# Streams kept in on-chip memory between stages, and the first queries and keys loaded inside the projections' stages

## The diff under test

Two tiles h and n stay in SBUF from the first stage to the last, and every stage reads and writes them in place; the stores, the waits for them and the loads are gone, also the encoder's output through DRAM and the stored halves of the last attention. Weights of att0p, encode, attep, ret and att1p are loaded during an earlier stage. At the end of each projections' stage SyncE waits for the parts to be stored and then issues the loads of the queries and keys of the first 2 units (att0, att1), 12 transfers a unit, ahead of the barrier; for the experts' attention it does so for 3 units (36 transfers) in the middle of the stage, behind the third expert's values. The key loads of ScalarE's queue are gone. In norm1 and norm4 the sums are loaded first. The queries and keys lie in the tile that the recurrent weights take later.

```diff
-def stage_tok(nc, x, w_tok, b_tok, h_out):
+def put_pairs(eng, tile, k, src, u, slots, loaded):
+    for slot, part in enumerate(slots):
+        by_half = src[u:u + 1, part].rearrange("o (p f r) t -> f r (o p) t", f=2, r=HD)
+        for f in range(2):
+            at = P // 2 * f + slot * HD
+            eng.dma_start(tile[at:at + HD, k, :, 0:T], by_half[f]).then_inc(loaded[k], 16)
+def put_triples(eng, tile, k, src, u, slots, loaded):
+    for slot, part in enumerate(slots):
+        eng.dma_start(tile[slot * HD:(slot + 1) * HD, k], src[u:u + 1, part].rearrange("o (h r) t -> r (o h) t", r=HD)
+                      ).then_inc(loaded[k], 16)
+def stage_tok(nc, x, w_tok, b_tok, h_sb, load_next):
...
                 sp.dma_start(x_sb[:, b], x[:, b]).then_inc(x_loaded[b], 16)
-            for b in range(B):
-                sp.wait_ge(step, 4 * b + 4)
-                sp.dma_start(h_out[:, b], h_sb[:, b % 2]).then_inc(stored[b % 2], 16)
-            sp.wait_ge(stored[0], 16)
+            load_next(sp)
...
+            if o_in is not None:
+                sp.dma_start(sum_sb[:, 0, 0:wide(0)], sum_in[0][:, :, 0:pieces[0][1]]).then_inc(loaded[0], 16)
+                sp.dma_start(o_sb[:, 0, 0:wide(0)], o_in[0][:, :, 0:pieces[0][1]]).then_inc(loaded[0], 16)
+                sp.dma_start(w_sb[:], w_o).then_inc(w_loaded, 16)
             if cols is not None:
                 sp.dma_start(col_sb[:], cols).then_inc(w_loaded, 16)
             if o_in is not None:
-                sp.dma_start(w_sb[:], w_o).then_inc(w_loaded, 16)
+                for b in range(1, N):
+                    lo, hi = pieces[b]
+                    sp.dma_start(sum_sb[:, b, 0:wide(b)], sum_in[0][:, :, lo:hi]).then_inc(loaded[b], 16)
+                    sp.dma_start(o_sb[:, b, 0:wide(b)], o_in[0][:, :, lo:hi]).then_inc(loaded[b], 16)
             if pick is not None:
                 sp.dma_start(pick_sb[:], pick).then_inc(pick_loaded, 16)
-            for b, (lo, hi) in enumerate(pieces):
-                sp.dma_start(h_sb[:, b], h_in[:, 0, lo:hi]).then_inc(loaded[b], 16)
-                if o_in is not None:
-                    sp.dma_start(o_sb[:, b], o_in[0][:, :, lo:hi]).then_inc(loaded[b], 16)
-                    sp.dma_start(sum_sb[:, b], sum_in[0][:, :, lo:hi]).then_inc(loaded[b], 16)
-            for b, (lo, hi) in enumerate(pieces):
-                new = fresh(b)
-                if h_out is not None:
-                    sp.wait_ge(h_done, b + 1)
-                    sp.dma_start(h_out[:, 0, lo + new:hi], h_sb[:, b, new:]).then_inc(h_stored, 16)
-                if norm:
-                    sp.wait_ge(ready, b + 1)
-                    sp.dma_start(n_out[:, 0, lo + new:hi], y_sb[:, b] if conv else n_sb[:, b, 1 + new:width + 1]).then_inc(n_stored, 16)
+            if load_next is not None:
+                load_next(sp)
             if h_out is not None:
-                sp.wait_ge(h_stored, 16 * N)
-            if norm:
-                sp.wait_ge(n_stored, 16 * N)
-            if pick is not None:
-                for n, (dst, src) in enumerate(((n_half, own[:, 0]), (h_half, own[:, 1]))):
-                    sp.wait_ge(own_done, 2 * n + 2)
-                    sp.dma_start(dst, src).then_inc(own_stored, 16)
-                sp.wait_ge(own_stored, 32)
+                sp.wait_ge(h_done, 1)
+                sp.dma_start(h_out, h_sb[:, 0]).then_inc(h_stored, 16)
+                sp.wait_ge(h_stored, 16)
         @block.tensor
         def _(pe):
...
-        def put_source(sp, e):
-            sp.dma_start(s_sb[:, e % 2], src[e].rearrange("k p b t -> p k (b t)")).then_inc(s_loaded[e % 2], 16)
         @block.sync
         def _(sp):
+            q_sb, k_sb, loaded = first_units
             for m in range(QK):
                 sp.wait_ge(part_stored[m], 32 * JOBS + 1)
+            for u in range(2):
+                put_triples(sp, q_sb, u, q_parts, u, Q_PARTS, loaded)
+                put_triples(sp, k_sb, u, k_parts, u, K_PARTS, loaded)
...
-            put_source(0)
-            for e in range(experts):
-                sp.dma_start(w_sb[:, e], w_qkv[e].rearrange("(k p) n -> p k n", p=P)).then_inc(w_loaded[e], 16)
-                sp.dma_start(col_sb[:, e], cols[e]).then_inc(w_loaded[e], 16)
-                sp.dma_start(vb_sb[:, e], v_bias[e:e + 1].partition_broadcast(P)).then_inc(w_loaded[e], 16)
-                if e == 0 and experts > 1:
-                    put_source(1)
+            def put_first():
+                q_sb, k_sb, loaded, count = first_units
+                for m in range(QK):
+                    sp.wait_ge(part_stored[m], 32)
+                for u in range(count):
+                    put_pairs(sp, q_sb, u, q_pair, u, Q_PAIR, loaded)
+                    put_pairs(sp, k_sb, u, k_pair, u, K_PAIR, loaded)
             for e in range(experts):
                 for m in range(NT):
                     lo, hi = TT[m]
                                  v_sb[:, m].rearrange("p g h d -> p g (h d)")).then_inc(v_stored[m], 16)
                     if e and m < QK:
                         put_parts(e - 1, m)
-                if e + 2 < experts:
-                    put_source(e + 2)
+                if e == 2:
+                    put_first()
             for m in range(QK):
...
         root_done, r_done = sem("root_done"), sem("r_done")
-        stored = [sem(f"stored{k}") for k in range(2)]
         JOBS = B * E
         block = ctx.enter_context(nc.Block())
         @block.sync
         def _(sp):
-            sp.dma_start(n_sb[:, 0], n_in[:, 0]).then_inc(n_loaded[0], 16)
             for e in range(E):
-                sp.dma_start(w1_sb[:, e], w1[e]).then_inc(w_loaded[e], 16)
-                sp.dma_start(w2_sb[:, e], w2[e].rearrange("(k p) n -> p k n", p=P)).then_inc(w_loaded[e], 16)
-                sp.dma_start(col_sb[:, e], cols[e]).then_inc(w_loaded[e], 16)
-            for b in range(1, B):
-                sp.dma_start(n_sb[:, b], n_in[:, b]).then_inc(n_loaded[b], 16)
-            for n in range(JOBS):
-                sp.wait_ge(h_done, n * 2 + 2)
-                sp.dma_start(e_out[n % E].rearrange("c p b t -> p c b t")[:, :, n // E:n // E + 1]
-                             .rearrange("p c o t -> p c (o t)"), h_sb[:, n % 2]).then_inc(stored[n % 2], 16)
-            for k in range(2):
-                sp.wait_ge(stored[k], 16 * (JOBS // 2))
+                load_next(sp, e)
...
-        @block.sync
-        def _(sp):
-            def put_h(i):
-                sp.wait_ge(ready, i)
-                lo, hi = CHUNKS[i - 1]
-                sp.dma_start(h_out[:, 0, lo:hi], h_sb[:, 0:hi - lo]).then_inc(stored, 16)
-            def trip(i, first, last):
-                lo, hi = CHUNKS[i]
-                if not first:
-                    sp.wait_ge(log_mm, i * E + 1)
-                    sp.dma_start(n_sb[:, 0:hi - lo], n_in[:, 0, lo:hi]).then_inc(n_loaded, 16)
-                for e in range(E):
-                    sp.wait_ge(u_mm, (i * E + e) * 4 + 4)
-                    if e == 1:
-                        if not first:
-                            put_h(i)
-                            sp.wait_ge(stored, i * 16 + 1)
-                        sp.dma_start(h_sb[:, 0:hi - lo], h_in[:, 0, lo:hi]).then_inc(h_loaded, 16)
-            for i in range(trips):
-                trip(i, i == 0, i == trips - 1)
-            put_h(trips)
-            sp.wait_ge(stored, 16 * trips + 1)
...
-        loaded = [sem(f"loaded{b}") for b in range(B)]
         qk_mm, qk_out, v_mm, v_out = sem("qk_mm"), sem("qk_out"), sem("v_mm"), sem("v_out")
         s_mm, sd_done, sg_done, a_done, o_mm = sem("s_mm"), sem("sd_done"), sem("sg_done"), sem("a_done"), sem("o_mm")
-        ready, stored = sem("ready"), sem("stored")
+        ready = sem("ready")
         block = ctx.enter_context(nc.Block())
-        @block.sync
-        def _(sp):
-            for n, w in enumerate((w_q, w_k, w_v)):
-                sp.dma_start(w_sb[:, n], w).then_inc(w_loaded, 16)
-            sp.dma_start(dec_sb[:], decay).then_inc(w_loaded, 16)
-            for b in range(B):
-                sp.dma_start(n_sb[:, b], n_in[:, b]).then_inc(loaded[b], 16)
-                sp.dma_start(h_sb[:, b], h_in[:, b]).then_inc(loaded[b], 16)
...
         def _(sp):
-            put_queries(sp, 0, 0)
-            put_values(sp, 0, 0)
             sp.dma_start(ident_sb[:], ident).then_inc(ident_loaded, 16)
-            for k in range(1, FIRST):
-                put_unit(sp, k, k)
+            for k in range(FIRST):
+                put_values(sp, k, k)
...
-            put_keys(act, 0, 0)
...
     def scratch(name, shape, dt=F32):
         return nc.dram_tensor(f"scratch_{name}", list(shape), dt, kind="Internal").ap()
-    def attention(name, src, w, cols, v_bias, experts, heads, scale, own=None, exp_scale=None, reserve=None, space=None):
+    def attention(name, source, weights, experts, heads, scale, own=None, exp_scale=None, reserve=None, space=None, halves=None):
```

(118 more changed lines are left out.)

278 lines of the change are left out of this document (96 added, 182 removed).

## The program it belongs to

```python
h  = scan_conv(x)                                   # tok: gates by matmul, then a scan over time
h  = h + attn0(layernorm(h)) @ Wo0 + bo0            # 8 heads, softmax (norm0, att0, norm1)
n  = layernorm(h)
for e in range(4):                                  # four experts, 256 wide
    m = ln(relu(n @ ew1 + eb1) @ ew2 + eb2)         # encode
    m = attention(m @ aiw + aib, 16 heads) @ aow    # atte
    m = concat(lstm_forward(m), lstm_backward(m))   # lstm: 749 dependent steps each way
    out_e = ln(relu(gates(m) @ dw1 + db1) @ dw2 + db2)   # decode
h  = h + sum_e(out_e * softmax(n @ router)[e])
h  = h + retention(layernorm(h))                    # norm2, ret
n  = layernorm(h); n = n + depthwise_conv(n)        # norm3
out = h + topk_attention(n) @ Wo1                   # att1, norm4
```

## Baseline

| | us |
|---|---|
| median of 3 runs | 4100.01 (4092.99 to 4262.53) |
| the profiled execution | 4099.52 |
| span of its slowest core | 4097.7 |
| PE busy | 3693.8 (90%) |
| DVE busy | 3448.4 (84%) |

### Profiler output for the unedited kernel

How to read it: one execution, slowest core, us unless ns; L and a number is a source line. 1 busy time by engine, 2 the same in 40 slices (tenths; PEclk the granted TensorE clock), 3 DMA queues, 4 the chain that set the end, 5 groups by cost and what they waited for, 6 DMA issues and landing times. The chain is left out here.

```text
span 4097.7 us, 249651 instructions; the slowest of 8 cores (4084.3 to 4097.7 us)
## 1 busy us (share of the span) xinstructions
PE 3693.8 (90%) x103786; PEld 3118.9 (76%) x103786; DVE 3448.4 (84%) x19193; ACT 1695.1 (41%) x7064; POOL 1712.7 (42%) x9063
## 2 busy tenths in 40 slices
PE   3566899989899999999999999999999999999635
PEld 1133333379899999999999999999999999985313
DVE  3335899654799999999999999999999999994347
ACT  1432788868333333333333333333333333333225
POOL 0000000000466666666666666666666666660003
PEclk6687899999999999999999999999999999999766
DMA  2138332054100001010000000000000000000030
GB/s 60 36 90 168 96 95 58 30 195 170 42 9 16 9 9 30 9 36 28 9 28 16 9 9 9 8 16 9 8 9 16 8 9 9 8 1 4 30 65 13
DMA packets 131308, 151.18 MB, mean 37 GB/s; under 512 B 16088, under 2 KB 116568, under 8 KB 129904
## 3 DMA queue, kind: packets, MB, share of 16 engines
q1 hardware_dynamic: 126224, 128.55, 11.5%
q0 software_dynamic: 3648, 17.83, 1.4%
q10 hardware_dynamic: 1056, 1.15, 0.2%
HBM read 93.02 MB, written 54.17 MB: 36 GB/s over the span
## 5 line engine op out<-in xcount | busy, mean ns | idle before, releaser
L2326 PE MATMUL lstm_z_ps<-lstm_w_mv,lstm_h_st 128*32 128x256 f16 x47936 | 1831.7, 273 | 5.8 <-DVE lstm_gates L2400 5.8
L2335 PE MATMUL lstm_z_ps<-lstm_w_mv,lstm_h_st 128*32 128x256 f16 x47936 | 1831.5, 273 | 5.1 <-POOL lstm_h_st L2367 5.1
L2405 DVE STREAM_TRANSPOSE lstm_zt<-lstm_z_ps 128x256 f32<-128x256 f32 x2996 | 1348.9, 450 | 30.0 <-PE lstm_z_ps L2335 10.4
L2391 ACT ACTIVATE lstm_gates<-lstm_z 128x16 f32<-128x16 f32 x2996 | 646.9, 216 | 1701.7 <-DVE lstm_z L2412 1701.7
L2335 PEld LDWEIGHTS lstm_z_ps<-lstm_w_mv,lstm_h_st 128*32 128x32 f16 x47936 | 1289.4, 97 | 26.2 <-POOL lstm_h_st L2367 5.5
L2326 PEld LDWEIGHTS lstm_z_ps<-lstm_w_mv,lstm_h_st 128*32 128x32 f16 x47936 | 1230.3, 96 | 85.8 <-DVE lstm_gates L2400 6.0
L2367 POOL TENSOR_TENSOR lstm_h_st<-lstm_hist,lstm_h_st 128x4 f16<-128x4 f32 x2992 | 659.8, 221 | 570.5 <-DVE lstm_prod L2419 570.2
L2362 POOL TENSOR_TENSOR lstm_hist<-lstm_o_scaled,lstm_tc 128x4 f32<-128x4 f32 x2996 | 612.3, 204 | 418.5 <-issue 7.0
L2412 DVE TENSOR_REDUCE lstm_z<-lstm_zt 128x16 f32<-128x48 f32 x2996 | 649.4, 217 | 0.2
L2356 POOL COPY lstm_zt<-lstm_xw 128x16 f32<-128x16 f32 x2996 | 599.6, 200 | 106.0 <-DMA lstm_xw<-scratch_xw 105.6
L2395 ACT ACTIVATE lstm_tc<-lstm_gates 128x4 f32<-128x4 f32 x2996 | 564.8, 189 | 0.3 <-DVE lstm_gates L2423 0.3
(11 more groups left out here) (247 smaller groups left out, 2133.6 us busy)
## 6 DMA issues: line engine op xcount, KB each, us to landing
lstm_xw<-scratch_xw SPq DMA_DIRECT2D x60, 384.0 KB, 3.6
scratch_xw<-xw_x SPq DMA_DIRECT2D x24, 748.0 KB, 3.5
xw_raw<-in_wh POOLq DMA_DIRECT2D x8, 1024.0 KB, 11.0
scratch_atte_v<-attep_v SPq DMA_DIRECT2D x24, 256.0 KB, 6.5
atte_v<-scratch_atte_v SPq DMA_DIRECT2D x16, 384.0 KB, 4.4
scratch_xw<-xw_x SPq DMA_DIRECT2D x8, 752.0 KB, 5.0
scratch_atte_o<-atte_u SPq DMA_DIRECT2D x16, 374.5 KB, 4.9
atte_q<-scratch_atte_q SPq DMA_DIRECT2D x96, 46.8 KB, 2.3
```

The lines of the kernel that those rows point to most:

```text
L2326: mm = nc.tensor.matmul(z_ps[g][32 * tile:32 * tile + 32, 0:GATE_COLS * 32], hi_alone(g, s, k), w_mv[:, d, own.start + s, k, tile, 1], sta ...
L2335: mm = nc.tensor.matmul(z_ps[g][32 * tile:32 * tile + 32, 0:GATE_COLS * 32], lo_then_hi(g, s, k), w_mv[:, d, own.start + s, k, tile, 0], s ...
L2391: nc.scalar.activation(gates[:, g, 0:GATE_COLS * PAIR], z_sb[:, g], ACT.Tanh, scale=0.5).then_inc(tanh_done[g], 1)
L2405: nc.vector.transpose(zt[:, g, j % 2, :, 0:PARTS_IN * SLOT], z_ps[g][:, 0:GATE_COLS * 32]).then_inc(turned[g], 1)
```

## Timing with the edit

The edit saved 1.4% of the run time.

The changed kernel is faster: the ratio to the kernel before is 0.9858, with a 95% interval of 0.9841 to 0.9875. That is 1.4%, clear of the noise and less than 2%. The median of all its executions, 4115.34 us, isn't used, because three of the six ran with the cores of a die at a lower clock, whatever the kernel; the other three took 4039.28, 4040.67 and 4042.09 us against 4092.99 to 4100.67 us before. The span of the profiled execution went from 4097.7 to 4038.9 us.

What follows compares the result with a forecast made beforehand. The recurrence, four fifths of the time with engines hardly waiting, bounds the kernel and stays. Borders between stages save about 69 us and early loads net -6, so 63 us: 4100 - 63 = 4037 us, range 4016 to 4062.

Steps and rivals of the forecast that it cites:

- The recurrence keeps its time: In the recurrence, four fifths of the time: the change does not edit it, so it saves and loses nothing.
- The rival: In the recurrence: tiles lying elsewhere add 30 ns to each of 2996 steps, 90 us, giving about 4127; no separate chance.
- A plain border loses one store's landing, and one load's issue and landing: At borders between stages: a store's landing and a load's issue and landing go, about 5 to 10 us each.
- the two stages in which the sums are loaded first: In norm1 and norm4: issues ahead of the sums are dropped, saving 3 us together.
- Ahead of the experts' projections 16 us go: Gap of 26.12 us ahead of the experts' projections: the store (5.0) and weights (9.7 and issues) go, about 16 us.
- The early loads cost the first and the last attention (att0, att1) 4 us each: Ahead of att0 and att1: SyncE alone issues 24 transfers before the barrier, 10 us; each loses about 4 us.
- the wait for the first keys behind the barrier: Ahead of an attention before the change: first keys and six query loads took about 6 us to the first matmul.
- The experts' attention hides its early loads and gains about 2 us net: Experts' attention: early loads hidden inside its stage gain about 6 of 26.92 us, less perhaps 4 for held-up stores.
- The sum: Whole kernel: about 69 us saved at borders and a net -6 from early loads, so 63 us saved in all.
- The other borders: Borders other than those into the attentions: savings of about 69 us together.
- the three stretches into the attentions: Ahead of att0, att1 and the experts' attention: early loads of queries and keys give a net of -6 us.

## Review

### Why the prediction was right, and where it was not

The outcome, 0.9858 of the time before or some 58 us less, is the removal of the streams' way through DRAM and of the weights' loads from the borders between stages. The recurrence takes about four fifths of the time and kept it. With the streams alone kept on the chip, the time outside the recurrence (all but the stretch from the experts' attention to the decoding) fell from 798.4 to 744.8 us; with the weights loaded early as well it was 720.9; the early loads of queries and keys, the third part of the change, brought it back up to 737.2.

- **The recurrence keeps its time.** Right. The stretch that holds it took 3281.7 us before and 3281.8 after. The rival, in which it slows because its tiles lie elsewhere, did not come.
- **A plain border loses one store's landing, and one load's issue and landing.** Right, nearly term by term. Predicted and measured: tok to norm0 6 and 5.9 us, norm0 to the projections 7 and 7.7, ahead of the encoder 7.5 and 7.2, decode to norm2 5 and 4.3, ahead of the retention 9 and 9.8, from the retention to the last projections 15.5 and 16.9, and the two stages in which the sums are loaded first 3 and 2.0 together (4.4 by the gaps of TensorE ahead of them). The forecast gave streams and weights one price. With the weights alone put back in their own stages, 4.4 of the 7.7 us, 3.3 of the 7.2, 2.8 of the 9.8 and 4.5 of the 16.9 were lost again. The Trainium skill's page "DMA: Bandwidth & Descriptors" says in "Anatomy of one DMA" that most of a transfer's fixed time of about 2 us is the receipt of the write. That was measured there on GpSimd's queue. By its formula 374.5 KB would take 2.9 us, an estimate; the trace of the kernel before has 2.7 and 3.1 us for the stores of streams of this size from SyncE's queue, so it agrees.
- **Ahead of the experts' projections 16 us go.** Nearly right, 14.3. With the weights put back at the start of the stage the gap of TensorE there rose from 10.0 to 17.3 us, so 7.3 of it were the weights. The rest is put down to the encoder's output through DRAM by subtraction.
- **The early loads cost the first and the last attention (att0, att1) 4 us each.** Right for att0, and too large for att1. The stretches from the projections' first matmul to the attention's grew by 1.7 and 0.7 us. With the early loads undone they took 26.2 and 26.4 us against 30.2 and 27.5, so the loads cost 4.0 and 1.1. The rest of the difference in att0, 2.3 us, is a gain of the streams and weights in the same stretch, which the prediction had not counted. For att1 it had the wait for the first keys behind the barrier at about 6 us; that wait was 9.3 to 9.9 us before the change, against 6.3 to 7.1 in att0, so the early loads gave more back there.
- **The experts' attention hides its early loads and gains about 2 us net.** This is the step that failed. The stretch from the experts' projections' first matmul to their attention's grew by 4.4 us, from 93.0 to 97.4. With the early loads undone there alone it took 88.4, so they cost 9.0 us. They are 36 issues of 0.48 us each, 17.3 us in a row in the queue that also stores the stage's results. I had allowed 4 us for stores held up; the next stage began about 10 us later than before the change and 15 later than without early loads, and only 6 to 7 came back behind the barrier. With 12 early loads in place of 36 the stretch fell to 85.6 us.
- **The sum.** 63 us predicted, 61 measured outside the recurrence. The other borders gave 68.1 us against 69. That the three stretches into the attentions took back 6.8 us against 6 is luck: it is the sum of an early-load cost of about 14 us, where I had 6, and of 7 us that streams and weights gave there and that I had left out.

The same page of the Trainium skill says, in "Issuing engines are not separate DMA queues", that issuing from several engines at once saves only the issuing time, "which is usually small relative to the DMA itself". For one transfer that holds here too, 0.46 us against the 2.0 to 2.3 us in which 46.8 KB land. For many it does not: the landings overlap and the issues of one queue do not, and 24 of them take 11.1 us. In the kernel before, ScalarE issued the six loads of the first keys while SyncE issued the six of the first queries.

The first attention itself, from its first matmul to the next stage's, took 94.3 us in the changed kernel and 91.7 without early loads, but that is not shown to be their doing. With them it took 91.1 to 93.6 us in three other runs, and 92.6 without them in another. Two things are open: whether the early loads would be free in ScalarE's queue, which was not tried, and how much the early loads and the weights together add to the streams, which is 7.6 us by the stretches and 2 us or less by whole executions.

### What to carry to other kernels

At a border with a barrier, count the transfers that stand in the path and how long each lands; a stream kept in SBUF gives back a store and a load, 3 to 7 us at a border here, and weights loaded a stage early 3 to 7 us more. Before moving loads ahead of a barrier, multiply their number by the issue time in the trace (0.46 us here), compare that with the wait behind the barrier that they save (6 to 10 us here), look at what else the same queue has to do there, and move only those that the first matmul needs. Against none, 12 early loads gained 0.7 to 3.2 us a stage by the traces, while 24 lost 4.0 and 1.1 and 36 lost 9.0.

### What the runs showed of the hardware

TensorE's granted clock stood at 0.81 in some stretches of dense f32 matmuls, between the half and the full level. On core 2 of the kernel without early loads it stayed there from 801 to 962 us. On core 0 of the changed kernel run again the clock was 1.00 from 700 to 800 us, with PE busy for 93.50 of 100 us, and 0.81 from 830 to 900 us, with PE busy for 69.49 of 70 us. It fell in pairs of cores: with the early loads undone, cores 2 to 5 had 0.81 from 830 to 900 us and the other four 1.00. It cost such a core about 22 us in the stretch that holds these matmuls (3305 against 3279 to 3285 us), and about 11 in the experts' projections (99.8 against 88.8 us). In the run without early loads, from 830 to 900 us, PE ran 360 matmuls on core 2 at 0.81 and 414 on core 7 at 1.00. What sets it off was not tested. The Trainium skill's page "TensorE: Matmul & The Clock Gate" tells in "Seeing it yourself" of a peak-current limiter that sets the clock of a whole die to 13/16. The level agrees with this trace's 0.81; that it takes a whole die does not, as in that run two cores of each die kept 1.00.
